# The copies of the last layer's expert weights, issued by ScalarE in VectorE's place

## The chip, the cores and the metric

The kernel runs on one core of one Trainium2 chip. A core has TensorE (PE, matmuls, with PEld for its weight loads), VectorE (DVE), ScalarE (ACT), GpSimd (POOL) and SyncE (SP, which here issues DMAs). Each works through its own instructions in order; between engines the program synchronises with semaphores. The metric is the device time of one execution in microseconds, the median of several runs.

## The reference

Two decoder layers over x of 8 x 256 tokens of width 128, fp32. Each is: x plus a mixer, x plus an attention over a context, x plus a mixture of experts. The last of these six is what the change touches:

```python
scores = jnp.einsum('btd,ed->bte', x, gate_w)            # 8 experts
topk_scores, topk_idx = jax.lax.top_k(scores, 2)
topk_probs = jax.nn.softmax(topk_scores, axis=-1)
total_probs = jnp.sum(jax.nn.one_hot(topk_idx, E) * topk_probs[..., None], axis=-2)
h12 = jnp.einsum('btd,ehd->bteh', x, w12)                # w12: 8 x 512 x 128
h1, h2 = (h12[..., :H], h12[..., H:])                    # H = 256
hidden = jax.nn.silu(h1) * h2
expert_out = jnp.einsum('bteh,edh->bted', hidden, w3)
y = jnp.sum(total_probs[..., None] * expert_out, axis=-2)
```

Every token is sent to its two best experts and gets their outputs back, weighted.

## The kernel before

The 2048 tokens are 16 tiles of 128. For the last layer's experts they are cut into three parts of 8, 4 and 4 tiles (`PARTS`). For each part the kernel picks the two experts of each token, works out a row for it (DVE, `best_two` and `route`), and POOL scatters the rows, sorted by expert, into a DRAM buffer of *slots*: 128 rows that all belong to one expert. A part of 8 tiles has 2 x 8 + 7 = 23 slots, the two others 15 each, so there are 53 slots, numbered n = 0 to 52, in groups of four (the last group of a part has three).

The slots of part 0 begin while the attention of the last batches is still running. All engines are written out in one common sequence of steps (`for step in range(LAST)`, with `LAST` in the hundred range), and each engine's block says what it does in a step. `SLOT_START` gives the step of each part's first slot; `slots_at(step)` gives the slot of a step, and `slots_at(step, 1)` that of the step before. In the step ahead of a part's first slot, the part's first group is turned (transposed) and the weights of its first two slots are fetched.

One slot n in the steady state is this:

- SP has loaded the group's rows (L660); PE turns a group of four tiles at a time (L1604) and ACT copies them out of PSUM into `f_xgT` (L1101, the turn copy), some steps ahead of their use.
- The expert's weights, 128 x 512 f32, are copied from `w12` (all experts, in `scan_room`) to one of two buffers `w12_now[:, n % 2]` (in `sel_room`): `f_weights`, L2097 to L2108, on DVE. The expert's number is not known when the kernel is built, so a register is loaded with it from `f_expert_of` (`value_load`, L2102) and used as the address. The copy waits until slot n - 2 has been multiplied (`f_h`), since it overwrites its weights.
- PE multiplies: four products of 128 x 128 by 128 x 128, eight instructions in the trace, into bank n % 2 (L1624); it waits for the weights (`f_w`) and for the product of slot n - 2 (`f_mul`).
- ACT takes the silu of the first 256 columns (L1113).
- DVE multiplies it with the other 256 (L2190).
- PE multiplies the result with the expert's second matrix (L1640), in the step after, and every fourth slot DVE copies the group's outputs out of PSUM (L2204), after which SP stores them (L677).

On PE, the order in a step is: turning of a group, first product of slot n, second product of slot n - 1. On ACT: attention work, turn copy, the Exp of the gate weights (L1106), silu of slot n. On DVE: attention work, residual add of a batch (L2157), statistics (L1658) and norm (L1674), the gate copy, `best_two` (first instruction L2067), `route` (the placing, first instruction L1849), the two first weight copies of a part, product of slot n, weight copy of slot n + 2, group copy.

Behind the last slot POOL gathers each token's two rows (L854), DVE adds them to X with their weights (L2211) and SP stores the result.

## Time and profile before

| | |
|---|---|
| median of 3 runs | 608.53 us (608.47 to 608.61) |
| profiled execution | 610.93 us |
| its span in the trace | 609.2 us |
| PE busy | 489.8 us (80%), 4946 matmuls |
| PE weight loads | 383.4 us (63%) |
| DVE busy | 355.2 us (58%) |
| ACT busy | 250.1 us (41%) |
| POOL busy | 244.0 us (40%) |
| the slots of the last layer | 477 to 586 us of the span |

The rows come from one profiled execution, so sums of them stand against its 610.93 us, of which 609.2 are the span. Busy matmul time isn't PE at its peak, since matmuls overlap and their ends are modelled: the distance from one group's start to the next is a better measure than a group's duration. Where the profile says that an instruction waited for "issue", it names no other engine; the engine's own queue may have been at work.

### The profile page before, as it was taken

What the parts mean: (1) busy time and instruction counts of PE and PEld (TensorE: products, weight loads), DVE (VectorE), ACT (ScalarE), POOL (GpSimd) and SP (SyncE); (2) the same over time, 40 slices, a digit from 0 to 9 for tenths busy, and PEclk for the clock granted to TensorE, in tenths of its full rate; (3) what the DMA queues carried; (4) which work ended last, traced back from release to release, by engine and by line L of the source; (5) the groups of instructions that cost most, each with busy time, mean ns of one, the idle gap of its engine ahead of it and who ended that gap; (6) DMA issues with size and microseconds to landing.
All of it is one profiled execution on the core that took longest, in us unless ns stands there. A gap on an engine that the chain in (4) does not pass through costs nothing.

```text
span 609.2 us, 13830 instructions
## 1 busy us (share of the span) xinstructions
PE 489.8 (80%) x4946; PEld 383.4 (63%) x4950; DVE 355.2 (58%) x1169; ACT 250.1 (41%) x548; POOL 244.0 (40%) x342
## 2 busy tenths in 40 slices
PE   3786988776899978778899998999676576999940
PEld 1355877654788976457566666676444476999940
DVE  3754589785366741664366667566643566566671
ACT  5736645405655627654243433333223223232310
POOL 5437477244771515110033333233247150437422
PEclk9988999666999989989999999999856698899985
DMA  9998000003298201005001110111002520326222
GB/s 294 229 351 231 1 2 1 2 9 91 69 123 108 73 24 50 2 3 209 2 1 20 10 19 10 19 19 19 1 20 51 125 62 18 111 82 161 71 87 60
DMA packets 120930, 43.27 MB, mean 71 GB/s; under 512 B 77224, under 2 KB 118080, under 8 KB 120128
## 3 DMA queue, kind: packets, MB, share of 16 engines
q1 hardware_dynamic: 117136, 34.84, 24.7%
q0 software_dynamic: 3584, 7.35, 4.5%
q8 instruction: 42, 0.69, 0.5%
q10 hardware_dynamic: 144, 0.20, 0.2%
q14 instruction: 24, 0.20, 0.1%
HBM read 25.19 MB, written 17.18 MB: 70 GB/s over the span
## 4 chain that ended last, share of the span: by engine, by line
PE 62%; DVE 16%; ACT 7%; issue 6%; POOL 3%; DMA 3%; DVEq 0%; SPq 0%; POOLq 0%; ACTq 0%
PE bank L1624 7%; PE bank L1387 5%; PE bank L1442 5%; PE bank L1375 5%; PE bank L1485 4%; PE bank L1640 4%; PE bank L1547 3%; PE bank L1533 3%; DVE first_max_of L2136 3%; PE bank L1468 3%; PE bank L1427 2%; PE bank L1275 2%; PE bank L1334 2%; PE bank L1259 2%; PE bank L1488 1%
## 5 line engine op out<-in xcount | busy, mean ns | idle before, releaser
L832 POOL TENSOR_SCALAR_AFFINE_SELECT score_room<-score_room 128x256 f32<-128x256 f32 x128 | 48.0, 407 | 125.0 <-ACT score_room L1069 124.9
L1069 ACT ACTIVATE score_room<-bank 128x1152 f32<-128x1152 f32 (+1 forms) x43 | 48.3, 1122 | 105.3 <-PE bank L1536 105.3
L1624 PE MATMUL bank<-sel_room 128*128 128x128 f32 x424 | 60.5, 288 | 0.9 <-issue 0.4
L1624 PEld LDWEIGHTS bank<-sel_room 128*128 128x128 f32 x424 | 54.3, 201 | 3.5 <-issue 1.9
L2123 DVE TENSOR_REDUCE first_max_of<-bank 128x3 f32<-128x384 f32 (+1 forms) x43 | 23.9, 556 | 51.6 <-PE bank L1488 51.6
L854 POOL DMA_INDIRECT w_room<-part_outputs,f_rows x32 | 31.3, 979 | 41.4 <-DMA part_outputs<-sel_room 32.5
L846 POOL DMA_INDIRECT part_rows<-XN,f_rows x32 | 31.4, 981 | 38.1 <-DVE f_rows L2086 29.9
L1003 ACT ACTIVATE h_room<-bank,scan_room 128x128 f32<-128x128 f32 x120 | 34.2, 366 | 29.2 <-PE bank L1375 28.5
L1113 ACT ACTIVATE h_room<-bank 128x256 f32<-128x256 f32 x53 | 20.3, 383 | 54.5 <-PE bank L1624 54.5
L1640 PE MATMUL bank<-ctxT,h_room 128*128 x212 | 34.9, 288 | 7.6 <-DVE h_room L2190 7.1
L2136 DVE TENSOR_REDUCE first_max_of<-bank 128x3 f32<-128x768 f32 (+1 forms) x43 | 40.6, 943 | 0.0
L1375 PE MATMUL bank<-XNT,scan_room 128*128 128x128 f32 x240 | 33.0, 282 | 4.3 <-issue 3.6
L1387 PE MATMUL bank<-w_room,h_room 128*128 x240 | 34.4, 287 | 1.4 <-ACT h_room L1003 1.3
L1640 PEld LDWEIGHTS bank<-ctxT,h_room 128*128 128x128 f32 x212 | 28.7, 197 | 9.7 <-issue 9.0
L2108 DVE COPY sel_room<-scan_room 128x512 f32 x53 | 23.1, 435 | 20.1 <-issue 16.3
L1547 PE MATMUL bank<-score_room,v_room 128*32 128x128 f32 (+1 forms) x512 | 30.7, 362 | 3.5 <-POOL score_room L832 3.5
L1375 PEld LDWEIGHTS bank<-XNT,scan_room 128*128 128x128 f32 x240 | 30.0, 197 | 5.1 <-issue 4.1
L1468 PE MATMUL bank<-neg_ij_b,ident_b 128*128 128x256 bf16 x128 | 21.4, 276 | 14.0 <-DVE first_max_of L2136 12.8
L1387 PEld LDWEIGHTS bank<-w_room,h_room 128*128 128x128 f32 x240 | 29.9, 196 | 3.8 <-issue 1.9
L2190 DVE TENSOR_TENSOR h_room<-bank,h_room 128x256 f32<-128x256 f32 x53 | 22.4, 423 | 16.5 <-ACT h_room L1113 9.0
L1533 PE MATMUL bank<-QM,w_room 32*128 32x256 f32 x256 | 31.0, 435 | 0.9 <-ACT score_room L1069 0.9
L794 POOL DMA_INDIRECT XN<-slot_outputs,from_row x16 | 15.9, 995 | 34.5 <-DVE X L1979 17.8
(312 smaller groups left out, 1156.6 us busy)
## 6 DMA issues: line engine op xcount, KB each, us to landing
w_room<-in_w SPq DMA_DIRECT2D x2, 2048.0 KB, 11.6
part_outputs<-sel_room SPq DMA_DIRECT2D x11, 256.0 KB, 2.3
scan_room<-in_w SPq DMA_DIRECT2D x1, 2048.0 KB, 7.6
slot_rows<-OV SPq DMA_DIRECT2D x2, 960.0 KB, 17.2
part_rows<-OV SPq DMA_DIRECT2D x2, 960.0 KB, 9.6
score_room<-slot_rows SPq DMA_DIRECT2D x6, 256.0 KB, 3.9
slot_outputs<-XNT SPq DMA_DIRECT2D x6, 256.0 KB, 2.7
w_room<-part_rows SPq DMA_DIRECT2D x6, 256.0 KB, 4.4
```

The source lines that it names most:

```text
L832: last = pool.affine_select(cells, cells, [[0, 2], [1, P]], ALU.is_ge, 0.0, base=0, channel_multiplier=-1)
L846: pool.indirect_dma_start(out=f_xg_d[h], out_offset=bass.IndirectOffsetOnAxis(ap=f_rows[:, j, t:t + 1], axis=0), in_=XN[:, t, :], in_offse ...
L1003: last = act.activation(hS[:, n % 2, k, :], ps[2 + n % 2][:, k * P:(k + 1) * P], ACT.Gelu, bias=b1_now[:, n % 2, k:k + 1])
L1069: act.activation(pT[:, v % RING, 0:n, :], banks(3, n)[:, :, 0:CUT], ACT.Exp, scale=-float(AD) ** -0.5).then_inc(e_p, 1)
L1375: last = pe.matmul(ps[2 + n % 2][:, k * P:(k + 1) * P], w1_now[:, n % 2, k * P:(k + 1) * P], xgT[:, g % C, i * P:(i + 1) * P], start=True, ...
L1387: last = pe.matmul(o, hS[:, n % 2, k, :], w2[:, bass.ds(e, 1), k, :], start=(k == 0), stop=(k == FK - 1))
L1468: pe.matmul(cells, ident_b[:], neg_ij_b[:].unsqueeze(1).to_broadcast([P, 2, P]), start=True, stop=False, skip_group_check=True)
L1533: pe.matmul(ps[3 + n % 3][:, 0:S], KT[rows, m, 0:P], QM[rows, m % AHEAD, :], start=True, stop=True)
L1547: last = pe.matmul(o, w, pT[:, n // 3 % RING, n % 3, i * S:CUT if i else S], start=(i == 0), stop=(i == 1))
L1624: last = pe.matmul(ps[n % 2][:, k * P:(k + 1) * P], w12_now[:, n % 2, k * P:(k + 1) * P], turned, start=True, stop=True)
L1640: last = pe.matmul(ps[3 + group % 2][:, (m % CT) * P:(m % CT + 1) * P], f_hS[:, n % 2, GH + k, :], w3[:, bass.ds(e, 1), k, :], start=(k == ...
L2136: dve.tensor_reduce(best[:, :, AD + 1], banks(0, n)[:, :, P:CUT], AX.X, ALU.max).then_inc(e_max, 1)
```

## The change

`f_weights` moves from the DVE block to the ACT block, as `act.activation(..., ACT.Copy)` in place of `dve.tensor_copy`. On ACT it stands behind the turn copy and the Exp in the step ahead of a part, and behind the silu of slot n (for slot n + 2) otherwise; on DVE it stood behind the product of slot n. The wait ahead of the very first copy is for `e_j`, which PE signals for the attention's last scores, where DVE's was for `e_i`. PE waits for `f_w` as before.

```diff
@@ scalar
+            def f_weights(h, m):
+
+                n = FIRST_SLOT[h] + m
+                if m == 0:
+                    act.wait_ge(f_expert, h + 1)
+                e = act.value_load(f_expert_of[0:1, n:n + 1], min_val=0, max_val=E - 1)
+                if n == 0:
+                    act.wait_ge(s_w12, 16)
+                    act.wait_ge(e_j, SETS)
+                if n >= 2:
+                    act.wait_ge(f_h, n - 1)
+                act.activation(w12_now[:, n % 2, :], w12[:, bass.ds(e, 1), :].rearrange("p a f -> p (a f)"), ACT.Copy).then_inc(f_w, 1)
...
+                for h, start in enumerate(SLOT_START):
+                    if step == start - 1:
+                        for m in range(2):
+                            f_weights(h, m)
                 slot = slots_at(step)
...
                     act.activation(f_hS[:, n % 2, 0:GH, :], ps[n % 2][:, 0:GH * P].rearrange("p (k c) -> p k c", k=GH),
                                    ACT.Silu).then_inc(f_silu, 1)
+                    if slot[1] + 2 < F_SLOTS[slot[0]]:
+                        f_weights(slot[0], slot[1] + 2)
@@ vector
-            def f_weights(h, m):
-
-                n = FIRST_SLOT[h] + m
-                if m == 0:
-                    dve.wait_ge(f_expert, h + 1)
-                e = dve.value_load(f_expert_of[0:1, n:n + 1], min_val=0, max_val=E - 1)
-                if n == 0:
-                    dve.wait_ge(s_w12, 16)
-                    dve.wait_ge(e_i, SETS)
-                if n >= 2:
-                    dve.wait_ge(f_h, n - 1)
-                dve.tensor_copy(w12_now[:, n % 2, :], w12[:, bass.ds(e, 1), :].rearrange("p a f -> p (a f)")).then_inc(f_w, 1)
...
-                for start in SLOT_START:
-                    if step == start - 1:
-                        for m in range(2):
-                            f_weights(SLOT_START.index(start), m)
                 slot = slots_at(step)
...
                     dve.tensor_tensor(f_hS[:, n % 2, GH:, :], ps[n % 2][:, GH * P:].rearrange("p (k c) -> p k c", k=GH),
                                       f_hS[:, n % 2, 0:GH, :], ALU.mult).then_inc(f_mul, 1)
-                    if m + 2 < F_SLOTS[h]:
-                        f_weights(h, m + 2)
```

## Rows read from the trace of the kernel before

**Rows 1.** The page's part 4: the chain that ended last, by engine.
```profile
PE 62%; DVE 16%; ACT 7%; issue 6%; POOL 3%; DMA 3%; DVEq 0%; SPq 0%; POOLq 0%; ACTq 0%
```

**Rows 2.** Timeline, part 1: start us, duration us, engine, line, output<-input, count [idle before].
```profile
540.56 1.13 PE L1624 MATMUL bank<-sel_room 128*128 128x128 f32 x8
...
541.52 0.61 PE L1640 MATMUL bank<-ctxT,h_room 128*128 x4
...
541.72 0.38 ACT L1113 ACTIVATE h_room<-bank 128x256 f32<-128x256 f32 x1 [1.15 <-PE bank L1624]
...
541.97 1.06 PE L1624 MATMUL bank<-sel_room 128*128 128x128 f32 x8
542.14 0.42 DVE L2190 TENSOR_TENSOR h_room<-bank,h_room 128x256 f32<-128x256 f32 x1 [0.36 <-PE bank L1640]
...
542.86 0.61 PE L1640 MATMUL bank<-ctxT,h_room 128*128 x4
542.89 0.43 DVE L2108 COPY sel_room<-scan_room 128x512 f32 x1 [0.33 <-issue]
...
543.42 1.13 PE L1624 MATMUL bank<-sel_room 128*128 128x128 f32 x8
```

**Rows 3.** Instructions of line L2102: duration ns min/median/max, first and last start us.
```profile
L2102 DVEq TENSOR_LOAD <-f_expert_of x53: 298/306/694, 476.8 to 582.3; - x53
```

**Rows 4.** Timeline of ACT: first and last of the 15 silus of parts 1 and 2.
```profile
538.86 0.38 ACT L1113 ACTIVATE h_room<-bank 128x256 f32<-128x256 f32 x1 [1.59 <-PE bank L1624]
...
560.14 0.38 ACT L1113 ACTIVATE h_room<-bank 128x256 f32<-128x256 f32 x1 [1.15 <-PE bank L1624]
...
563.28 0.38 ACT L1113 ACTIVATE h_room<-bank 128x256 f32<-128x256 f32 x1 [1.56 <-PE bank L1624]
...
584.71 0.38 ACT L1113 ACTIVATE h_room<-bank 128x256 f32<-128x256 f32 x1 [1.15 <-PE bank L1624]
```

**Rows 5.** Chain in order of time: start us, us, what; one group's transposes.
```profile
569.47 0.44 PE bank L1604 x4
```

**Rows 6.** Timeline of DVE in part 0, slots 5, 9 and 10 and what follows them.
```profile
496.56 0.42 DVE L2190 TENSOR_TENSOR h_room<-bank,h_room 128x256 f32<-128x256 f32 x1 [0.21 <-DVE X L2157]
...
497.76 0.87 DVE L1658 BATCH_NORM_STATS2 stats<-X 128x6 f32<-128x128 f32 x4
...
506.29 0.42 DVE L2190 TENSOR_TENSOR h_room<-bank,h_room 128x256 f32<-128x256 f32 x1 [0.74 <-ACT h_room L1113]
...
507.78 0.18 DVE L2067 TENSOR_REDUCE amax<-aff 128x4 f32<-128x32 f32 x1
...
511.46 0.42 DVE L2190 TENSOR_TENSOR h_room<-bank,h_room 128x256 f32<-128x256 f32 x1 [0.96 <-ACT h_room L1113]
...
512.56 0.18 DVE L1849 COPY scan_room<-bank 128x32 f32<-128x32 f32 x1
```

**Rows 7.** Groups of ACT by form: busy us, mean ns | idle before, releasers.
```profile
L895 ACT ACTIVATE scan_room<-scan_room 128x512 f32<-128x512 f32 x4 | 2.5, 631 | 4.8 <-DVE scan_room L1702 4.8
...
L1113 ACT ACT_TABLE_LOAD x2 | 2.6, 1283 | 0.0
```

**Rows 8.** Timeline of ACT in the first layer: two queued instructions, one behind the other.
```profile
27.94 0.63 ACT L895 ACTIVATE scan_room<-scan_room 128x512 f32<-128x512 f32 x1 [2.64 <-DVE scan_room L1702]
28.47 0.48 ACT L876 ACTIVATE XN<-X,offset,rstd 128x128 f32<-128x128 f32 x1
```

**Rows 9.** Timeline at the start of part 1: turn copy and first product.
```profile
536.67 0.60 ACT L1101 ACTIVATE sel_room<-bank 128x512 f32<-128x512 f32 x1 [0.60 <-PE bank L1604]
...
537.69 1.13 PE L1624 MATMUL bank<-sel_room 128*128 128x128 f32 x8 [0.24 <-issue]
```

**Rows 10.** Timeline at the second product of slot 0.
```profile
488.69 0.71 PE L1640 MATMUL bank<-ctxT,h_room 128*128 x4 [2.83 <-DVE h_room L2190]
```

**Rows 11.** Line L660, the first load of part 2's rows: issue and landing.
```profile
L660 SPq DMA_DIRECT2D w_room<-part_rows x1: 444/444/444, 553.7 to 553.7; - x1
...
DMA to landing us min/median/max: 5.2/5.2/5.2
```

## The prediction

> **What bounds the kernel now.** I read the page's chain first [rows 1]: TensorE is 62% of it and DVE 16%, so the program is mostly a string of matmuls, and a change pays only where that string has holes or where DVE carries it. The change touches the last layer's slots alone (477 to 586 us), so next comes the timeline there, over one period of the slot loop [rows 2]. In that fence h(n) is the eight-instruction group of L1624, y(n) the four of L1640, s(n) the silu of L1113, m(n) the product of L2190, w(n) the weight copy of L2108. The names follow by count: its first row is h(25), followed by y(24), s(25), h(26), m(25), y(25), w(27), h(27).
>
> When nothing holds PE, a y is followed 0.45 us later by an h (541.52 to 541.97) and an h 0.89 later by a y (541.97 to 542.86): 1.34 us a slot. But h(27) comes 0.56 after y(25), and the first matmul of such a late group waits for its own weight load too (the group takes 1.13 instead of 1.06): 0.18 lost. What held it: w(27) starts at 542.89, takes 0.43, ends at 543.32, and h(27) starts 0.10 later. So a loop runs beside PE: h(n) ends, 0.03 later s(n) takes 0.38, 0.04 later m(n), then w(n+2) 0.75 after m(n) started, 0.43 of copy, 0.10, h(n+2) of 1.13. Sum 0.03 + 0.38 + 0.04 + 0.75 + 0.43 + 0.10 + 1.13 = 2.86 us for two slots, against PE's own 2.68. The 0.75 is mostly the register load of the expert's number, a DVE queue instruction of 306 ns median and 694 at worst [rows 3], followed by register arithmetic; m(n) itself isn't needed by w(n+2), it only stands ahead of it in DVE's order.
>
> How much that is in all: from first to last silu of part 1, 15 slots, 21.28 us; of part 2, 21.43 [rows 4]. PE's own need for these 14 steps is 14 x 1.34 = 18.76 plus one group of four transposes at 0.44 [rows 5] and one of three at 0.33: 19.53. Holes: 1.75 and 1.90 us, or 0.125 a slot; for the nine steps of part 0 behind slot 13, 1.1 at that rate. Sum 4.75 us.
>
> Between slots 5 and 12 of part 0 it is another matter: DVE also does the last batch's statistics, the top two and the placing of the last part, and PE waits for DVE. There each w stands in DVE's chain [rows 6].
>
> **The change part by part.** Removed from DVE: 53 copies of about 0.43 us, each with its register load. Added to ACT: 53 copies. The trace has no ACT copy of this form; the nearest row is SBUF to SBUF, 128x512 f32, 631 ns [rows 7]. I take 0.63. No table is loaded for it: L1113 has only two table loads in its 53 silus [rows 7], though the turn copies of L1101, one a group and of the same function, stand among them. Queued ACT instructions overlap: one starts at 28.47 while its predecessor, from 27.94 for 0.63, is still on until 28.57 [rows 8]. So a copy occupies ACT for some 0.54.
>
> The one unknown is the spacing G from a silu's start to the copy behind it on ACT (register load, arithmetic, wait, dispatch). The nearest row is DVE's 0.75 [rows 2]. From below it can't be under 0.29, the silu less the overlap; from above I take 1.13, which is a load that starts only when the silu has ended (0.38 + 0.75). I take 0.75: by the row, DVE's load of 0.31 and its arithmetic run beside the product of 0.42, and nothing in the program makes ACT's differ.
>
> (a) Loop of two slots with the copy on ACT: 0.03 + 0.75 + 0.63 + 0.10 + 1.13 = 2.64 us. That is under PE's 2.68, so PE sets the pace. ACT's period is 0.75 + 0.54 = 1.29, under 1.34. The 4.75 us of holes go, and what comes late next is ACT.
>
> (b) Give-backs. At the start of a part ACT has a turn copy (L1101) first, then the two first weight copies. In part 1 the turn copy starts at 536.67 and h(23) at 537.69 [rows 9]. Now w(23) comes at 536.67 + 0.75 = 537.42, ends 538.05, h(23) starts 538.15: 0.46 later, in each of two parts. Then s(23) at 539.31, w(25) 540.06 to 540.69, and the next turn copy behind it until 541.20, where it used to be done while ACT was idle; s(24) comes at 541.11 instead of 540.64, m(24) ends at 541.95, y(24) can go at 542.08 and PE is free for it at 541.78: 0.30 and 0.07 for the late weight load, 0.37 for each part. The slow register loads (0.39 above the median at worst) find a slack of only 0.04 in loop (a), and later turn copies delay their silu a little: I put 0.35 on each of the three stretches. So: rest of part 0, -1.1 + 0.35 = -0.75; part 1, -1.75 + 0.46 + 0.37 + 0.35 = -0.57; part 2, -1.90 + 1.18 = -0.72.
>
> (c) The routing stretch, where DVE is what PE waits for [rows 6]. m(5) starts at 496.56 and ends at 496.98, the statistics begin at 497.76, with w(7) between: 0.78. m(5) itself was released last by DVE's own residual add, which stood behind w(6); I estimate it 0.3 earlier. Together -1.05. m(9) ends at 506.71, the top two begins at 507.78: -1.05. m(10) ends at 511.88, the placing begins at 512.56: -0.65. PE's next work hangs on each of the three (norm, placing matmuls, y(11)), one behind the other, so they add: -2.75. I give 0.25 back for w(5) ahead of the attention's last copy on ACT and for w(11) ahead of the table load of the Exp: -2.5.
>
> (d) Hidden: w(0) and w(1) ran while PE waited for loaded rows; on ACT they come only behind the first turn copy and the Exp, up to 0.3 later than h(0) and h(1) could use them. PE idles 2.83 us before y(0), waiting for m(0) [rows 10], and DVE's placing of part 1, which m(0) stands behind, doesn't move. That covers it; without it, the 0.3 would show. The new wait for e_j (all exponentials' inputs) was met long before. No DMA is moved. On SP, the loads of part 2's rows stand behind a store that waits for the group copy L2204, which comes earlier with DVE relieved; the first lands 5.2 us after 553.7 [rows 11], some 1.6 before its transposes at 560.5, and PE's way there shortens by well under that. Behind the loop the stores, gathers and residuals follow the last y in a fixed chain, so what the loop gains reaches the end.
>
> Sum: -2.5 - 0.75 - 0.57 - 0.72 = -4.5 us. From the profiled execution's 610.93 us (span 609.2 and 1.7 around it) that is 606.4; the median of the runs, 608.53, is 2.4 lower, and on it I forecast 604.0.
>
> **The rivals.**
> *B, the loop moves to ACT at the same length (no change).* If G is 0.97, loop (a) is 2.86 again and the holes stay. At G = 1.05 it is 2.94, against a mean of 2 x (21.28 - 0.77) / 14 = 2.93 before: no gain in 37 steps, and each part start costs 0.46 + 0.30, its second slot 0.37 + 0.30, together 2.9 for two parts; less the 2.5 of (c), 608.9. At 0.97 it is 0.3 less at the starts and up to 1.3 in the loop. I take 608.2. Against it: the load is 306 ns on DVE in the median [rows 3].
> The Trainium skill, DMA: Bandwidth & Descriptors, section "Latency and other measured facts", gives a register load (tensor_load) a floor of about 600 ns. Rows 3 have 306 in the median and 694 at worst, so by the trace it is no floor on DVE. If ACT paid it each time, G would be some 0.3 more, 1.05, which is this rival; by that rule the sum would be 608.9 instead of 604.0.
>
> *C, ACT becomes the engine that sets the pace (slower).* If ACT's load doesn't run beside its silu, G is 1.13 and ACT's period 1.13 + 0.54 = 1.67; four slots with a turn copy (0.51 of it not overlapped) are 7.19 us, against 21.28 / 14 x 4 = 6.08 before: 0.28 a slot, 10.3 in 37 steps; less (c) and with 0.4 at the two starts each, +8.6: 617. From G = 0.85 on a load that isn't overlapped loses time per slot (4 x (G + 0.54) + 0.51 = 6.08). For it: no row shows a register load on ACT. Against it: DVE overlaps its own, and ACT shows the same kind of queue [rows 8].
>
> *D, it doesn't do what it says:* a table load with each copy or silu, 1.28 us each, would cost over 100 us. The L1101 row speaks against it.
>
> *E, the give-backs are smaller or larger.* With none but the two part starts, -2.75 - 4.75 + 0.92 = -6.6: 601.9. With each of (b) doubled and (c) at half, -1.25 - 0.4 + 0.6 + 0.45 = -0.6: 607.9.
>
> **How the numbers follow.** The forecast's own region, 602.3 to 606, has 0.60; a smaller gain, 606 to 607.3, 0.10; more, below 602.3, 0.05; B 0.15; C 0.09; D 0.01. A measurement of this kernel can tell about 0.2% from no change, 1.2 us: faster is below 607.3, slower above 609.7. Faster 0.75, same 0.15, slower 0.10. The range takes in E's low end and B's high end, 601.9 to 608.9, and leaves out C and D.
>
> **What would show it.** (a): silu starts 1.34 apart in steady slots, w's row on ACT at 0.60 to 0.63 each and 0.75 behind its silu's start; h rows of 1.06 in place of 1.13. B or C would show as 0.97 or more between silu and copy, C also as an ACT without idle time. (b): h(23) and h(38) later behind their transposes by about half a microsecond, and a gap ahead of y(24). (c): the statistics, the top two and the placing right behind m(5), m(9) and m(10), and y(11) about 2.5 us earlier; if it isn't, PE or ACT held one of the three. The forecast is wrong if ACT's load is slower than DVE's by more than 0.2, or if TensorE's granted clock falls in another place because its waits lie elsewhere.

## The result, and the profile after

| | before | after |
|---|---|---|
| median | 608.50 us (606.68 to 608.61, 4 runs) | 600.97 us (599.65 to 601.83, 4 runs) |
| ratio, 95% interval | | 0.9873 (0.9836 to 0.9909) |
| profiled execution, its span | 610.93, 609.2 | 599.65, 597.9 |
| start of h(0), the first product of slot 0 | 482.7 | 477.5 |
| from there to the end of the span | 126.5 | 120.4 |

The kernel is 7.5 us faster; 4.5 were forecast, and 600.97 lies 0.9 below the range. The two profiled executions are 11.3 us apart, more than the medians. Of that, 5.2 us stand ahead of h(0), where the change does nothing. Whether they belong to it is the first thing to settle (runs 1 to 5 below). "The first profile" of a kernel is the profiled execution of this table.

In the changed kernel the lines are: L1067 register load, L1073 weight copy, L1114 turn copy, L1130 silu (all ACT); L1623 transposes, L1643 first product, L1659 second product (PE); L2192 product (DVE). The page's busy times and its chain by engine, after:

```profile
PE 481.0 (80%) x4950; PEld 377.7 (63%) x4950; DVE 334.0 (56%) x1116; ACT 282.0 (47%) x601; POOL 242.5 (41%) x342
...
PE 59%; DVE 17%; issue 7%; ACT 7%; POOL 6%; DMA 2%; POOLq 0%; ACTq 0%; DVEq 0%
```

ACT has 31.9 us more, about 53 copies of 0.63 less what it saved elsewhere, and DVE 21.2 less. The chain by engine [rows 1] hardly changed, so these shares say nothing of where 7.5 us went. The timeline does. Two slots in the steady state of part 1 (start us, duration us, engine, line), where rows 2 stood before:

```profile
538.97 0.39 ACT L1130 ACTIVATE h_room<-bank 128x256 f32<-128x256 f32 x1
539.21 1.06 PE L1643 MATMUL bank<-sel_room 128*128 128x128 f32 x8
539.38 0.42 DVE L2192 TENSOR_TENSOR h_room<-bank,h_room 128x256 f32<-128x256 f32 x1 [0.92 <-PE bank L1659]
539.61 0.63 ACT L1073 ACTIVATE sel_room<-scan_room 128x512 f32 x1 [0.26 <-issue]
540.11 0.61 PE L1659 MATMUL bank<-ctxT,h_room 128*128 x4
540.31 0.39 ACT L1130 ACTIVATE h_room<-bank 128x256 f32<-128x256 f32 x1
540.55 1.06 PE L1643 MATMUL bank<-sel_room 128*128 128x128 f32 x8
```

Each product group takes 1.06 and they stand 1.34 us apart: PE sets the pace. The weight copy takes 0.63 as predicted, but starts 0.64 behind its silu's start, where I had taken 0.75. The instructions of a line, here of the register load's (duration ns min/median/max), give part of the reason:

```profile
L1067 ACTq TENSOR_LOAD <-f_expert_of x53: 272/278/894, 475.4 to 570.7; - x53
```

and of the copy's line

```profile
L1073 ACT ACTIVATE sel_room<-scan_room x53: 622/632/635, 476.7 to 571.4; 128x512 f32 x53
```

The load is 278 ns in the median, against 306 on DVE [rows 3], and the register arithmetic behind it 152 against 190: together 0.07 of the 0.11. At worst the load takes 894. The same line, kept to the window from 474 to 477 us, shows where the longest are:

```profile
L1067 ACTq TENSOR_LOAD <-f_expert_of x2: 886/890/894, 475.4 to 476.8; - x2
```

They are the first two, the loads for w(0) and w(1). In the three stretches of which the sum was made the slowest were 322 ns (rest of part 0), 444 (part 1) and 486 (part 2). The first and last silus of parts 1 and 2, in the timeline of ACT, where rows 4 stood before:

```profile
530.08 0.38 ACT L1130 ACTIVATE h_room<-bank 128x256 f32<-128x256 f32 x1 [0.60 <-PE bank L1643]
...
550.01 0.38 ACT L1130 ACTIVATE h_room<-bank 128x256 f32<-128x256 f32 x1 [0.96 <-PE bank L1643]
...
553.44 0.39 ACT L1130 ACTIVATE h_room<-bank 128x256 f32<-128x256 f32 x1 [0.61 <-PE bank L1643]
...
573.42 0.38 ACT L1130 ACTIVATE h_room<-bank 128x256 f32<-128x256 f32 x1 [0.96 <-PE bank L1643]
```

Part 1 takes 19.93 us from first to last silu (21.28 before), part 2 19.98 (21.43 before), against PE's own need of 19.53. So 1.35 and 1.45 us went, net of what the second slot of a part gives back. The start of part 1, where rows 9 stood before, timeline of ACT:

```profile
526.66 0.38 ACT L1130 ACTIVATE h_room<-bank 128x256 f32<-128x256 f32 x1 [0.96 <-PE bank L1643]
527.54 0.60 ACT L1114 ACTIVATE sel_room<-bank 128x512 f32<-128x512 f32 x1 [0.50 <-PE bank L1623]
528.18 1.29 ACT L1073 ACTIVATE sel_room<-scan_room 128x512 f32 x2
530.08 0.38 ACT L1130 ACTIVATE h_room<-bank 128x256 f32<-128x256 f32 x1 [0.60 <-PE bank L1643]
530.89 0.63 ACT L1073 ACTIVATE sel_room<-scan_room 128x512 f32 x1 [0.43 <-issue]
531.42 0.58 ACT L1114 ACTIVATE sel_room<-bank 128x512 f32<-128x512 f32 x1
531.90 0.38 ACT L1130 ACTIVATE h_room<-bank 128x256 f32<-128x256 f32 x1
```

h(23) starts at 528.91, 0.10 after the first of the two copies that stand behind the turn copy (528.18 + 0.63 + 0.10): the give-back at the part's start is there. The gap between s(22) and s(23) is 3.42 us, 3.18 before: +0.24, not +0.46. The second slot's silu waits behind a weight copy and a turn copy: 1.82 us behind the first, as forecast (1.80).

The routing stretch, DVE, where rows 6 stood before:

```profile
490.10 0.42 DVE L2192 TENSOR_TENSOR h_room<-bank,h_room 128x256 f32<-128x256 f32 x1 [0.87 <-PE bank L1659]
490.45 0.86 DVE L1677 BATCH_NORM_STATS2 stats<-X 128x6 f32<-128x128 f32 x4
...
498.94 0.42 DVE L2192 TENSOR_TENSOR h_room<-bank,h_room 128x256 f32<-128x256 f32 x1 [1.50 <-ACT h_room L1130]
499.29 0.18 DVE L2086 TENSOR_REDUCE amax<-aff 128x4 f32<-128x32 f32 x1
...
503.34 0.42 DVE L2192 TENSOR_TENSOR h_room<-bank,h_room 128x256 f32<-128x256 f32 x1 [1.33 <-ACT h_room L1130]
503.69 0.18 DVE L1868 COPY scan_room<-bank 128x32 f32<-128x32 f32 x1
```

The statistics, the top two and the placing each start 0.35 us after the start of m(5), m(9) and m(10); before it was 1.20, 1.49 and 1.10. Of the 1.49, some 0.39 is one slow register load: DVE's load of 694 ns [rows 3] is the one that starts at 506.3, right behind m(9), for w(11), and in the three further profiles of the kernel before (below) the load for w(11) took 689, 711 and 603 ns. To add them up, both traces are laid on the first group's transposes. The timeline of PE before, with h(0) behind them:

```profile
480.05 1.09 PE L1604 MATMUL bank<-const,XNT 128*128 128x128 f32 x4 [5.57 <-DMA XNT<-part_rows]
...
482.69 1.84 PE L1624 MATMUL bank<-sel_room 128*128 128x128 f32 x8
```

and after, with h(0) and y(11):

```profile
474.29 1.09 PE L1623 MATMUL bank<-const,XNT 128*128 128x128 f32 x4 [5.55 <-DMA XNT<-part_rows]
...
477.48 2.05 PE L1643 MATMUL bank<-sel_room 128*128 128x128 f32 x8 [0.36 <-issue]
...
509.47 1.22 PE L1659 MATMUL bank<-ctxT,h_room 128*128 x4 [3.96 <-DVE h_room L2192]
```

The offset is 5.76. Less that, the statistics come 1.55 us earlier (497.76 to 490.45), the top two 2.73 (507.78 to 499.29), the placing 3.11 (512.56 to 503.69). For y(11), before, the timeline of PE has

```profile
518.35 1.22 PE L1640 MATMUL bank<-ctxT,h_room 128*128 x4 [3.16 <-DVE h_room L2190]
```

so it comes 3.12 earlier. Forecast were 1.05, 2.10, 2.75, and 2.5 at y(11). h(0) itself stands 2.64 behind the transposes before and 3.19 after, 0.55 more, because w(0) now waits behind the turn copy, the Exp and its slow load; nothing later inherits it, as m(0) starts 8.07 behind the transposes in both.

### The profile page after: what moved, and what is told of

Read it like the earlier page. It is cut to its first block, busy times and chain, and to the rows that moved or that the text cites. A ratio compares the mean times of both kernels' runs of the same rounds, so it can differ in the third digit from the quotient of the medians.

```text
span 597.9 us, 13834 instructions
## 1 busy us (share of the span) xinstructions
PE 481.0 (80%) x4950; PEld 377.7 (63%) x4950; DVE 334.0 (56%) x1116; ACT 282.0 (47%) x601; POOL 242.5 (41%) x342
## 4 chain that ended last, share of the span: by engine, by line
PE 59%; DVE 17%; issue 7%; ACT 7%; POOL 6%; DMA 2%; POOLq 0%; ACTq 0%; DVEq 0%
PE bank L1643 7%; PE bank L1461 5%; PE bank L1406 5%; PE bank L1394 5%; PE bank L1504 4%; PE bank L1659 4%; DVE first_max_of L2142 3%; PE bank L1487 3%; PE bank L1552 2%; PE bank L1566 2%; PE bank L1446 2%; POOL part_rows L846 2%; PE bank L1294 2%; PE bank L1507 2%; PE bank L1278 1%
## 5 line engine op out<-in xcount | busy, mean ns | idle before, releaser
L1643 PE MATMUL bank<-sel_room 128*128 128x128 f32 x424 | 59.3, 285 | 1.4 <-issue 1.4
L1643 PEld LDWEIGHTS bank<-sel_room 128*128 128x128 f32 x424 | 54.5, 201 | 1.9 <-issue 1.1
L2192 DVE TENSOR_TENSOR h_room<-bank,h_room 128x256 f32<-128x256 f32 x53 | 22.3, 424 | 47.6 <-PE bank L1659 29.4
L1073 ACT ACTIVATE sel_room<-scan_room 128x512 f32 x53 | 33.5, 632 | 13.9 <-issue 13.7
L1659 PE MATMUL bank<-ctxT,h_room 128*128 x212 | 34.2, 285 | 6.6 <-DVE h_room L2192 6.2
L1659 PEld LDWEIGHTS bank<-ctxT,h_room 128*128 128x128 f32 x212 | 28.7, 197 | 8.3 <-issue 8.3
L704 POOL TENSOR_TENSOR rstd<-vareps,power 128x4 f32<-128x4 f32 x14 | 14.4, 1032 | 29.3 <-DVE vareps L1685 29.3
## 6 DMA issues: line engine op xcount, KB each, us to landing
w_room<-in_w SPq DMA_DIRECT2D x2, 2048.0 KB, 11.3
```

The costliest lines, as they stand in the source:

```text
L1643: last = pe.matmul(ps[n % 2][:, k * P:(k + 1) * P], w12_now[:, n % 2, k * P:(k + 1) * P], turned, start=True, stop=True)
L1659: last = pe.matmul(ps[3 + group % 2][:, (m % CT) * P:(m % CT + 1) * P], f_hS[:, n % 2, GH + k, :], w3[:, bass.ds(e, 1), k, :], start=(k == ...
```

## The experiments

All gaps between silus below are read from the timeline of ACT. s(n) is the start of slot n's silu. "Parts" are s(22) to s(37) and s(37) to s(52), so each holds one part's start. They are 24.46 and 24.57 in the kernel before, 23.35 and 23.41 after.

**Where the gain is: the same two kernels again (runs 1 to 5).** The edit is one to three empty lines; line numbers move, nothing else does.

> The kernel before with one empty line more. Both theories expect no difference, ratio 1.000. What counts is the scatter: the profiled execution of before was 2.4 us above its median, and the slots began 5.8 us later in it than in the profile after. If run-to-run variation makes that (theory 1), this profile begins its first slot group's transposes anywhere from 474 to 480 us though nothing was changed. If the change itself makes the time ahead of the slots shorter (theory 2), this one begins them at 480 us as before.

> The changed kernel with one empty line more. Theory 1, the gain is only what the slot loop shows (5.5 us from the first transposes to the end): ratio 0.991. Theory 2, the change also shortens what runs ahead of the slots, by some 2 us: ratio 0.9875, as measured first.

> The kernel before, two empty lines more; a further profile. From h(0) to the span's end the first profile of before took 126.5 us and the second 129.3 (a clock drop in the routing stretch). Theory P, the gain beyond the 6.8 us of undisturbed profiles comes from such executions of before: this one is at 126 to 130 again, and the mean of all of before's profiles is 1 us or more above 126.5. Rival Q: always 126.5 but for one, and the extra gain lies ahead of the slots.

> As null_2. Theory P: 126 to 130 us from h(0) to the end. h(0) itself starts anywhere from 477.5 to 482.7 us, as in the fourteen profiles so far.

> The changed kernel, a further profile. From h(0) to the end 120.4 and 119.7 us so far. Theory P: 119.5 to 121 again, a narrower spread than before's. Rival Q: the same.

| | median us (range, runs) | ratio (95%) | h(0) starts at | h(0) to end |
|---|---|---|---|---|
| null_before | 608.84 (604.83 to 611.88, 12) | 0.999 (0.996 to 1.002) | 479.3 | 129.3 |
| null_2 | 608.32 (1) | | 480.1 | 126.4 |
| null_3 | 610.65 (1) | | 481.1 | 127.8 |
| after_again | 601.41 (599.62 to 603.01, 6) | 0.9875 (0.9838 to 0.9912) | 481.6 | 119.7 |
| after_2 | 604.48 (1) | | 483.1 | 119.6 |

The result repeats. The time ahead of h(0) does not follow the kernel: the four profiles of the kernel before have 482.7, 479.3, 480.1 and 481.1, the three of the kernel after 477.5, 481.6 and 483.1. So the 5.2 us of the first pair of profiles were chance, and nothing is left of the rival that the change shortens what runs ahead of the slots, as far as seven profiles with such a scatter can tell. From h(0) to the end the mean is 127.5 of four before and 119.9 of three after: 7.6 us, the whole difference of the medians. This cut flatters the change a little, since it moves h(0) itself later: 2.64 us behind the first transposes in all four profiles before, 3.19, 2.78 and 2.79 in the three after. Cut at the transposes, the means are 7.3 us apart. The tail behind the last silu is 24.5 in both (584.71 to 609.2, 573.42 to 597.9).

The kernel before varies more behind h(0), 126.4 to 129.3. The longest, null_before, shows where in its row of windows (stretch, us, busy time of PE, PEld, DVE, ACT, POOL, granted clock, DMA share, GB/s):

```profile
496.00:505.00 9.00, 7.38 (x50) 7.23 (x51) 4.40 (x13) 2.58 (x6) 1.03 (x1) 0.81 0.07 23
```

The first profile of the kernel before has in the same window:

```profile
496.00:505.00 9.00, 6.84 (x55) 6.14 (x55) 6.08 (x24) 1.84 (x6) 2.26 (x3) 1.00 0.15 44
```

A clock of 0.81 is a mixture of the two levels, 2.4 and 1.2 GHz, and s(5) to s(8), which lies mostly there, takes 8.83 us in place of 7.56. No profile of the kernel after has a clock under 1.00 in that window, nor has null_2 or null_3, so this drop is in one profile of seven. A second disturbance is in both kernels. From s(13) to s(14) it is 1.34 us in two profiles before and two after, but 2.49 in null_3, 2.30 in null_before and 2.33 in the first profile of the kernel after: there the clock of 0.50 (1.2 GHz) that follows the wait for y(11) lasts through most of h(14). Taking for each kernel the two profiles without either (the first and null_2 before, after_again and after_2), the distance is 6.8 us (126.45 against 119.65), or 6.7 cut at the transposes.

**One half of the slots each (runs 6 and 7).** ACT copies for slots 0 to 12 only, or for slots 13 to 52 only; DVE does the others as before, signalling on a semaphore of its own; `f_weights` stands on both engines and does nothing for the other's slots.

```diff
+        def by_dve_copy(n):
+            return n > 12          # act_rest_only: n <= 12
...
-                    pe.wait_ge(f_w, n + 1)
+                    mine = by_dve_copy(n)
+                    pe.wait_ge(f_wd if mine else f_w, sum(by_dve_copy(i) == mine for i in range(n + 1)))
```

> ACT copies the weights of slots 0 to 12 only, DVE those of slots 13 to 52. Theory 1: the routing stretch gives 3.0 us, the rest stays as before: -3.0 us, ratio 0.995; from slot 13 on the silus are 1.33 and 1.53 apart in turn. Theory 2 adds up to 2 us: -5. My recorded forecast gave this part 2.5.

> DVE copies the weights of slots 0 to 12, ACT those of slots 13 to 52. Theory 1: -2.5 us (0.3 in the rest of part 0, 1.1 in each of parts 1 and 2), ratio 0.996, silus 1.34 apart; the statistics and the top two begin as late as before. Theory 2 adds up to 2 us. My recorded forecast gave this part 2.0.

Measured: act_routing_only 605.40 us (603.15 to 608.00, 12 runs), 0.9947 (0.9918 to 0.9976); act_rest_only 606.57 (602.97 to 608.96, 12), 0.9962 (0.9933 to 0.9992). From h(0) to the end the profiles have 122.9 and 123.5, so 3.6 and 3.0 us less than 126.5, together 6.6. Of the routing half, s(5) to s(8) went from 7.56 to 6.23 and s(8) to s(10) from 7.80 to 7.00, while its parts stayed at 24.66 and 24.50; of the other half the parts went to 23.44 and 23.60 and s(13) to s(22) from 13.65 to 12.53. Each half acts on its own, and in the profiles they add. The whole runs give less, 0.53% and 0.38% against 1.27%, which the intervals allow.

**Is it the engine, or the place in the queue? (runs 8 to 10.)** All three leave the copy on DVE. dve_load_early loads the register ahead of the wait for the silu; dve_copy_first sets load and copy ahead of the product; dve_copy_mixed is the latter except in the steps that hold the placing of a part, where the copy stays behind the product.

```diff
@@ dve_load_early
+                    early = expert_number(h, m + 2) if m + 2 < F_SLOTS[h] else None
                     dve.wait_ge(f_silu, n + 1)
                     dve.tensor_tensor(...)
-                        f_weights(h, m + 2)
+                        f_weights(h, m + 2, early)
@@ dve_copy_mixed (dve_copy_first without "placing")
+                    placing = part_at(step, AT_PLACE) is not None
+                    if m + 2 < F_SLOTS[h] and not placing:
+                        f_weights(h, m + 2)
                     dve.wait_ge(f_silu, n + 1)
                     dve.tensor_tensor(...)
-                    if m + 2 < F_SLOTS[h]:
+                    if m + 2 < F_SLOTS[h] and placing:
                         f_weights(h, m + 2)
```

> The kernel before; only the register load of w(n+2) moves ahead of DVE's wait for silu n. Engine, copy and order of DVE's work stay. Theory L, the register load made the loop too long: the copy starts 0.34 us behind the product's start in place of 0.75, the loop of two slots is 2.45 instead of 2.86 us, PE's 2.68 rule, silus are 1.34 apart, parts 1 and 2 lose 1.3 to 1.7 us each, the routing stretch about 1: -4 to -5.5 us in all. Rival M, the engine matters (a copy on DVE holds up DVE whatever the load does): silus stay at 1.33 and 1.53, under 1 us gained.

> The kernel before; DVE copies w(n+2) ahead of the product of slot n, in place of behind it. Theory L: in steady slots load and copy run while silu n does, so silus are 1.34 apart as with ACT; but behind the placing of a part, load and copy now stand ahead of m(0) and of m(11), for which PE waits: 1.0 us lost twice, while the top two comes right behind m(9). -3.5 to -5 us in all. Rival M: no gain in steady slots.

> The kernel before; DVE copies w(n+2) ahead of the product of slot n, except in the two steps with a placing (slots 0 and 11), where it stays behind. Theory: what copy-first loses in these two steps (m(0) and m(11) came 1.0 us later) is kept: 1.0 to 2.0 us below the kernel with the copy always first (604.6), ratio 0.990 to 0.991, that is most of the change's gain with no work moved to ACT.

| | median us (range, runs) | ratio (95%) | h(0) to end | s(10) to s(13) | parts |
|---|---|---|---|---|---|
| dve_load_early | 603.60 (601.04 to 608.10, 12) | 0.9924 (0.9893 to 0.9954) | 121.4 | 11.39 | 22.58, 22.66 |
| dve_copy_first | 604.63 (599.79 to 607.53, 12) | 0.9929 (0.9896 to 0.9963) | 120.9 | 11.43 | 22.37, 22.38 |
| dve_copy_mixed | 600.77 (599.90 to 607.42, 6) | 0.9861 (0.9816 to 0.9905) | 119.9 | 10.35 | 22.38, 22.46 |

The timeline of dve_load_early, one slot of part 1:

```profile
542.08 0.38 ACT L1113 ACTIVATE h_room<-bank 128x256 f32<-128x256 f32 x1 [0.96 <-PE bank L1624]
...
542.32 1.06 PE L1624 MATMUL bank<-sel_room 128*128 128x128 f32 x8
542.49 0.42 DVE L2195 TENSOR_TENSOR h_room<-bank,h_room 128x256 f32<-128x256 f32 x1 [0.58 <-PE bank L1640]
542.84 0.42 DVE L2112 COPY sel_room<-scan_room 128x512 f32 x1
```

The copy starts 0.35 us behind the product's start instead of 0.75 [rows 2], and the silus are 1.34 apart. From first to last silu the parts take 19.52 and 19.51, which is 1.76 and 1.92 us less than before: all of the 1.75 and 1.90 us of holes, with no give-back at the start, which the move to ACT has. What made the loop long was the register load between product and copy. The move to ACT is one way to take it out of the loop, and at a part's start not the best. In the routing stretch the copy itself counts too, 0.43 us in DVE's chain. dve_copy_first takes it out of the way of the statistics and the top two, but lays it into the two placing steps, ahead of m(0) and m(11), for which PE waits; dve_load_early lays its register load there. In the kernel before, m(0) starts 8.07 us behind the first group's transposes and m(11) 5.22 behind the placing. It is 8.71 and 5.92 in dve_load_early, 9.15 and 6.30 in dve_copy_first. So s(10) to s(13) is 11.39 and 11.43, 10.98 before, and this is part of why the early load alone gets three fifths of the gain. Undoing the order in those two steps alone (dve_copy_mixed: 8.07 and 5.21 again) brings 10.35 and a ratio of 0.9861: with DVE alone, what the change gets with ACT, as near as the intervals tell. In its timeline of DVE the order is copy, product, then the top two at once:

```profile
501.81 0.43 DVE L2112 COPY sel_room<-scan_room 128x512 f32 x1 [1.17 <-PE bank L1624]
502.15 0.42 DVE L2197 TENSOR_TENSOR h_room<-bank,h_room 128x256 f32<-128x256 f32 x1
502.49 0.17 DVE L2067 TENSOR_REDUCE amax<-aff 128x4 f32<-128x32 f32 x1
```

**The size of G (runs 11 and 12).** On ACT, the register load ahead of the wait for h(n), or a second register load for each copy.

```diff
@@ act_load_early
+                    early = expert_number(slot[0], slot[1] + 2) if slot[1] + 2 < F_SLOTS[slot[0]] else None
                     act.wait_ge(f_h, n + 1)
@@ act_two_loads
+                act.value_load(f_expert_of[0:1, n:n + 1], min_val=0, max_val=E - 1)
                 e = act.value_load(f_expert_of[0:1, n:n + 1], min_val=0, max_val=E - 1)
```

> The changed kernel; the register load of w(n+2) moves ahead of ACT's wait for product n. The copy then starts 0.29 us behind the silu's start in place of 0.65. Theory: steady slots are bound by PE already, so they stay at 1.34; only the second slot of a part gains (its silu came 0.5 late behind copy and turn copy): 0.3 to 0.4 us in each of parts 1 and 2, under 1 us in all against the changed kernel, ratio 0.986 to 0.987 against before.

> The changed kernel with a second register load ahead of each copy on ACT, 0.45 us by the rows of L1067 (0.28, 0.15 and 0.02), so that the spacing G from silu to copy is 1.10 instead of 0.65. My recorded arithmetic: the loop of two slots is 1.89 + G = 2.99 us against PE's 2.68, so slots come 1.34 and 1.65 apart, parts 1 and 2 take 1.8 to 2.2 us more each than in the changed kernel, and the whole comes back to within 1.5 us of before. Rival: PE has more slack than I counted or ACT's queue hides the load; then under 1 us is lost.

Measured: act_load_early 600.15 us (599.49 to 602.26, 6 runs), 0.9857 (0.9819 to 0.9894), parts 22.94 and 22.94; act_two_loads 610.69 (608.57 to 613.93, 12), 1.0034 (1.0005 to 1.0064), parts 26.16 and 25.80. ACT in the timeline of act_two_loads:

```profile
546.16 0.36 ACT L1131 ACTIVATE h_room<-bank 128x256 f32<-128x256 f32 x1
547.19 0.63 ACT L1074 ACTIVATE sel_room<-scan_room 128x512 f32 x1 [0.66 <-issue]
547.72 0.36 ACT L1131 ACTIVATE h_room<-bank 128x256 f32<-128x256 f32 x1
548.71 0.63 ACT L1074 ACTIVATE sel_room<-scan_room 128x512 f32 x1 [0.63 <-issue]
```

and in that of act_load_early:

```profile
533.57 0.38 ACT L1135 ACTIVATE h_room<-bank 128x256 f32<-128x256 f32 x1 [0.60 <-PE bank L1648]
533.85 0.62 ACT L1077 ACTIVATE sel_room<-scan_room 128x512 f32 x1
534.37 0.59 ACT L1118 ACTIVATE sel_room<-bank 128x512 f32<-128x512 f32 x1
```

With two loads G is 0.99 to 1.03, and the silus stand 1.56 apart where they stood 1.34. This is rival B's condition made real, and the whole gain is gone: the gain hangs on G. It also shows that B was priced too low. I had given it the pace of before, by the loop of two slots (0.03 + 1.03 + 0.63 + 0.10 + 1.13, or 1.46 a slot). But in these rows each silu starts 0.53 behind its copy's start with no idle time ahead of it: ACT is full, and its own period of 1.03 + 0.53 = 1.56, C's bound, is longer than the loop's. The parts came out at 26.16 and 25.80, 1.7 and 1.2 us longer than before, 2.8 and 2.4 longer than after, where the expectation had 1.8 to 2.2. With the load ahead of the silu G is 0.28, the silu less the overlap, and the second slot's hole goes: the parts lose 0.41 and 0.47, with a hole-free rest of 19.51 (22.94 less the 3.43 of the start) against PE's 19.53.

**The granted clock in the routing stretch (runs 13 and 14).** In both kernels TensorE's granted clock falls there, behind waits of PE for DVE. The windows of the kernel after (columns as above):

```profile
505.00:514.00 9.00, 5.04 (x26) 4.86 (x25) 5.06 (x23) 2.12 (x6) 4.60 (x5) 0.69 0.19 59
```

In runs 13 and 14 `keep_busy`, matmuls into an idle bank whose results nobody uses, fills three of PE's waits: ahead of the norm of the last batch, of the placing of the last part, and of y(11).

```diff
@@ before_filled (after_filled has 5, 7 and 18)
+                    if c == C - 1:
+                        keep_busy(ps[5], 5)
...
+                    if h == len(PARTS) - 1:
+                        keep_busy(ps[5], 12)
...
+                    if step == SLOT_START[0] + 12:
+                        keep_busy(ps[5], 18)
```

> The kernel before; where PE waits for DVE in the routing stretch (ahead of the transposes of the norm, of the placing's matmuls and of y(11)) it multiplies 5, 12 and 18 times 128x512 bf16 into a bank that is free, results unused. Theory K: part of the gain of the change, some 1 to 2 us beyond the 6.2 that undisturbed segments show, is TensorE's granted clock, which drops in these waits in some executions (0.81 against 1.00 in one stretch of the unchanged kernel's second profile) and makes the next slots slow. Then this kernel's runs have a lower median by 1.5 to 3 us and less scatter (before: 606 to 613). Rival N: the clock isn't it; within 1 us of before with the same scatter.

> The changed kernel with fillers of 5, 7 and 18 at the same places. Theory K: the waits are shorter here and cost the clock less, so the fillers gain less than in before: 0 to 2 us, and the distance between the two filled kernels is 5.5 to 6.5 us, near the 6.2 of undisturbed segments, in place of 7.5. Rival N: unchanged, distance 7.5.

Measured: before_filled 608.04 us (604.51 to 609.55, 12 runs), 0.9965 (0.9936 to 0.9994), s(10) to s(13) 9.38 in place of 10.98; after_filled 600.09 (598.66 to 601.97, 6), 0.9832 (0.9799 to 0.9865), 8.62 in place of 10.35. After, unfilled, the timeline of PE goes on behind y(11) with

```profile
511.33 1.91 PE L1643 MATMUL bank<-sel_room 128*128 128x128 f32 x8
...
513.89 1.68 PE L1643 MATMUL bank<-sel_room 128*128 128x128 f32 x8
```

and in after_filled, where the fillers stand in the wait itself:

```profile
508.63 4.05 PE L1157 MATMUL bank<-warm,ident_b 128*128 128x512 bf16 x18
512.75 0.71 PE L1665 MATMUL bank<-ctxT,h_room 128*128 x4
```

y(11) takes 0.71 instead of 1.22, and each kernel gains 1.5 to 1.7 us between s(10) and s(13). The distance between the kernels did not shrink, where the expectation had 5.5 to 6.5 us: 0.9832 / 0.9965 = 0.987, as unfilled, and 124.8 against 118.1 us from h(0) to the end, 6.7. So this clock loss is common to both and doesn't explain why the gain is larger than forecast. The filler ahead of the norm stands at the very wait behind which null_before's drop begins (PE waits 1.26 us for the norm, its transposes start at 498.32, and the clock is 0.50 from 499 to 501). Filled, the kernel before has its slowest run at 609.55, unfilled beside it 613.88, but the distance of the medians stayed; with intervals of about 2 us on each side this neither shows nor rules out that such drops make up the last 0.7 us.

**The start of a part, and the best version (runs 15 and 16).** act_across_parts is act_load_early, and the first two weights of parts 1 and 2 are copied behind the last two silus of the part before, instead of behind the turn copy. across_filled adds the fillers (5, 7 and 18).

```diff
@@ act_across_parts, against act_load_early
-                for h, start in enumerate(SLOT_START):
-                    if step == start - 1:
-                        for m in range(2):
-                            f_weights(h, m)
+                if step == SLOT_START[0] - 1:
+                    for m in range(2):
+                        f_weights(0, m)
...
+                    ahead = n + 2
+                    if ahead < FIRST_SLOT[-1]:
+                        h2 = slot[0] + int(ahead >= FIRST_SLOT[slot[0] + 1])
+                        m2 = ahead - FIRST_SLOT[h2]
+                        if m2 == 0:
+                            act.wait_ge(f_expert, h2 + 1)
+                        early = expert_number(h2, m2)
```

> The changed kernel with the register load ahead of the silu's wait, and the first two weights of a part copied behind the last two silus of the part before, in place of behind the next part's turn copy. Theory: h(23) and h(38) waited for these copies; the silus around a part's start go from 3.43 apart to about 2.9, so 0.5 us less at each of two starts: 1.0 below the kernel with the early load alone (600.2), 599 us, ratio 0.984.

> The kernel with early register loads and weights copied across the parts' borders, with the fillers on PE as well. The fillers gave 1.6 us between the silus of slots 10 and 13 in before and 1.5 in the changed kernel; so 1.5 below the kernel without them (600.1): 598.6 us, ratio 0.981. If the gains don't add, 600.

Measured: act_across_parts 600.20 us (597.29 to 601.59, 6 runs), 0.9827 (0.9793 to 0.9861), parts 22.24 and 22.51, h(0) to end 117.4; across_filled 598.45 (596.40 to 602.13, 6), 0.9825 (0.9778 to 0.9872), h(0) to end 116.0. ACT at the start of part 1 in act_across_parts:

```profile
529.48 0.38 ACT L1140 ACTIVATE h_room<-bank 128x256 f32<-128x256 f32 x1 [0.43 <-PE bank L1653]
529.76 0.62 ACT L1077 ACTIVATE sel_room<-scan_room 128x512 f32 x1
530.36 0.60 ACT L1118 ACTIVATE sel_room<-bank 128x512 f32<-128x512 f32 x1
532.21 0.38 ACT L1140 ACTIVATE h_room<-bank 128x256 f32<-128x256 f32 x1 [1.25 <-PE bank L1653]
```

The silus are 2.73 apart there, 3.42 in the changed kernel and 3.18 in the one before; of this, part 2 gives 0.27 back between its first and last silu (19.78 against 19.51 in act_load_early). across_filled has the lowest median of all runs. Its interval overlaps that of the changed kernel (0.9836 to 0.9909), but from h(0) on its profile is 3.6 us shorter than the shortest of that kernel. Its step over act_across_parts is inside the intervals of the whole runs; the profiles show it at its place, s(10) to s(13) at 8.62 for 10.04.

## Why the prediction was right in direction and too small

The two undisturbed profiles of each kernel against the terms of the sum, cut at h(0):

| term | forecast | measured |
|---|---|---|
| routing stretch | -2.5 | -3.3 at s(13) (-3.1 at y(11), cut at the transposes) |
| rest of part 0 | -0.75 | -1.2 (s(13) to s(22), 13.65 and 13.61 to 12.39 twice) |
| part 1 | -0.57 | -1.1 |
| part 2 | -0.72 | -1.2 |
| sum | -4.5 | -6.8 |

**What bounds the kernel: right.** The slots are where all of the gain is, from h(0) to the end, and PE's own 1.34 a slot is the pace afterwards.

**(a), the loop: right in mechanism, G mis-sized.** I took 0.75 for G from the DVE row; it is 0.64. The loop with 0.64 is 2.53, further under PE's 2.68, so the steady slots don't feel the error; it saves 0.1 at each part's start. act_two_loads confirms that the loop decides, act_load_early that the register load is the movable piece of it. The holes of parts 1 and 2 were sized right (dve_load_early removes 1.76 and 1.92). That of the rest of part 0 was put at 1.1 and is 1.2.

**(b), the give-backs: the step that failed most.** The term "I put 0.35 on each of the three stretches" for slow register loads and turn copies measured nothing: in the steady slots of the kernel after, the silus are 1.34 apart, and the rest of part 0 takes 12.39, which is 9 x 1.34 plus 0.33 for a group of three transposes. The slack that I had counted, 0.04, was with the larger G; with 0.64 it is 0.15, and the loads in these stretches were at most 0.21 above the median (322, 444 and 486 ns at worst). The two longest of the first profile, 886 and 894, stand ahead of h(0) and h(1), where none had been reckoned with; what one load of that length would cost in the steady slots, no run shows. The start was put at 0.46 and cost 0.24 and 0.29: 0.11 less from G, and the transposes' release came 0.11 earlier behind the last silu (526.66 to 527.54, against 535.68 to 536.67). The second slot's 0.37 was right: the 14 steps hold 0.40 and 0.45 over PE's need. Together (b) was about 1.3 us too dear (1.05 and 0.39 for the two starts, less 0.11 for the second slots), which is over half of the 2.3 that the sum lacks; (c) is most of the rest.

**(c), the routing stretch: right in kind, the first term too small.** The piece between the product and what follows gave 0.85, 1.14 and 0.75 (0.78, 1.05 and 0.65 forecast), 0.39 of the 1.14 being the slow load for w(11). "I estimate it 0.3 earlier", of m(5), was 0.70 (496.56 - 480.05 against 490.10 - 474.29). "One behind the other, so they add" held for the top two and not quite for the placing: m(10) came 2.36 earlier, less than the top two's 2.73, so the placing gained 0.38 over it and not 0.65. The 0.25 given back isn't seen.

**(d) held.** The late w(0) and w(1) were put at up to 0.3. They make h(0) 0.14 or 0.15 later behind the transposes in two profiles and 0.55 in the first, with its slow load; s(1) comes 7.40 to 7.43 behind them, 5.85 to 5.89 in the undisturbed profiles before. It was covered all the same: m(0) starts 8.07 or 8.08 behind the transposes in every profile of both kernels, and s(2) comes 0.24 earlier than before. The tail behind the last silu is 24.5 in both.

**Why it fell out of the range.** The terms above, taken from 608.53, give 601.7, which is 0.2 below the range's low end. That end was rival E's, with no give-backs but the two starts; it lies too high because it took (c) at 2.75, its own forecast, as if (c) could not be larger. The other 0.7, from 6.8 to the medians' 7.5, stays open. A candidate is the lower granted clock in some executions of the kernel before (126.4 to 129.3 us from h(0) on, against 119.6 to 120.4). The prediction's last sentence named it, the clock falling in another place, but gave it no price, and the fillers didn't settle it.

**The rivals.** B fell on G: 0.64, not 0.97 and over. The Trainium skill's figure in DMA: Bandwidth & Descriptors, "Latency and other measured facts" (a floor of about 600 ns for a register load), is not borne out by the 272 ns minimum and 278 median of these 53 loads on ACT; by it the forecast was to be 608.9. C fell with it: the load ran beside the silu, and ACT has idle time (47% busy). D fell: there are two table loads in 53 silus, as before. E is the nearest, and on the side of its low end: the give-backs were smaller. But (c) was larger on top of it, and the median lies 0.9 below that end.

## What to carry to other kernels

Read a loop over engines as a sum in a timeline, and ask of each piece whether it needs what stands ahead of it. Here the copy needed neither the silu nor the product, only a place in the queue where its register load was not behind a wait; moving the load by a few lines on the same engine gave some three fifths of the gain (0.9924 against 0.9873; the intervals, 0.9893 to 0.9954 and 0.9836 to 0.9909, overlap a little), and moving load and copy, step by step where the other work allows, gave all of it (0.9861). Give-backs for which no row shows a loss should go into the range and not into the sum: three guesses of 0.35 us were nearly half of what a forecast that was right in mechanism fell short by. And the favourable end of a range must let the gains be larger than their forecast, not only the losses smaller.

## What the runs showed of the hardware

- A load of a register from SBUF takes 278 ns on ACT's queue in the median (306 on DVE's) and then 152 ns of arithmetic there (190), and it runs beside the engine's instruction ahead of it. Some loads take longer, up to 894 ns, and one did so each time: that for w(11) on DVE, 603 to 711 ns in all four profiles of the kernel before. What makes it slow is open. The address-dependent copy follows 0.64 us behind the start of its predecessor on ACT, 0.28 when the load is done ahead of that predecessor's wait, 0.99 to 1.03 with two loads.
- ACT's copy of 128x512 f32 from SBUF to SBUF took 622 to 635 ns, and a successor starts about 0.10 us ahead of its predecessor's end (533.85 behind a silu of 0.38 from 533.57). The Trainium skill, ScalarE: Activation LUTs, section "What ACT_TABLE_LOAD costs", has 186 ns plus 0.833 an element for an ACTIVATE with immediate scale and bias, an estimate of 612 here, and about 93 ns of overlap between two: the trace agrees with both, its median of 632 being 3% over the first.
- The same kernel's time ahead of the slots differs by up to 5.6 us between executions (477.5 to 483.1), so a pair of profiles shows a change of this size only when it is cut at a common event.
